# Half-job normalisation, repacked first transfers, a count per minimum and a folded last offset in a two-part attention kernel

## What was changed

Local probabilities are inverted and normalised in two halves of a job, and a turn begins its second half of transposes after the second. Every minimum counts on `maxed`, and every exponential waits for its own. The first 256 of the 768 columns of modulation weights come in one transfer with `centre`, `head_q` and the condition, `mean` comes by itself, and the first input in two parts. For the last layer, the normalisation's offset is multiplied by `w_1` and added to the MLP's bias beforehand, so that its normalisation is one operation. The last MLP's blocks are computed in another order, each in a bank of its own from the second step on. `WARM`, and all four strings of `ORDER`, are new (the strings are not shown); the warming at two turns and at one rotary stage is gone.

```diff
-WARM = [16, 2, 12, 3, 12, 12]
-WARM_TURNS = {36: 8, 37: 14}
-WARM_ROTARY = {(1, 1, 0): 12}
+WARM = [12, 2, 12, 3, 12, 12]
...
-        on_act = [("lnmats", lnmats[:], lnmats_in), ("wmod_first", wmod[:, 0:2 * D], wmod_in[:, 0:2 * D]),
-                  ("wmod_rest", wmod[:, 2 * D:], wmod_in[:, 2 * D:])]
-        on_sync = [("xT0", xT[:, 0, :], xT_in[:, 0, :]), ("w_qk", w_qk[:], qk_in), ("masks", masks[:], masks_in),
+        on_act = [("first", lnmats[:, 0:first], lnmats_in[:, 0:first]), ("wmod_rest", wmod[:], wmod_in)]
+        on_sync = [("xT0", xT[:, 0, 0:P], xT_in[:, 0, 0:P]), ("xT0_rest", xT[:, 0, P:], xT_in[:, 0, P:]),
+                   ("mean", mean, lnmats_in[:, first:]), ("w_qk", w_qk[:], qk_in), ("masks", masks[:], masks_in),
...
             if spread(s, l):
                 a, b = ps_s[:, 0, :], ps_s[:, 1, :]
-                return [[(1, 0, one(D0[s])), (1, 1, two(D0[s]))], [(0, 0, one(a)), (0, 1, two(a))],
-                        [(1, 2, one(D1[s])), (0, 2, one(b))]], one(ps_t)
+                return [[(1, 0, one(D0[s])), (1, 1, two(D0[s]))], [(1, 2, one(D1[s]))], [(0, 0, one(a))], [(0, 1, one(b))],
+                        [(0, 2, one(ps_v))]], one(ps_t)
...
+        def folds(s, n):
+            return (s, n) == (0, 2)
+        def biases(l, k):
+            return b1f[:, k:k + 1] if l == DEPTH - 1 else cols[:, l, 3 + k:4 + k]
...
                 for i in range(NC, len(JOBS)):
-                    pool.wait_ge(inverted, norms_done(i + 1))
-                    p = prob[1][:, i % NR[1], :].rearrange("p (w k) -> p w k", w=NW)
-                    nc.gpsimd.tensor_tensor(p, p, inv[1][:, i % NR[1], :].rearrange("p (w b) -> p w b", b=1).broadcast_to(
-                        p.shape), ALU.mult).then_inc(normed, 1)
-                    yield
+                    for t in range(NT):
+                        of = slice(2 * t, 2 * t + 2)
+                        pool.wait_ge(inverted, norms_done(i) + t + 1)
+                        p = prob[1][:, i % NR[1], :].rearrange("p (w k) -> p w k", w=NW)[:, of, :]
+                        nc.gpsimd.tensor_tensor(p, p, inv[1][:, i % NR[1], of].rearrange("p (w b) -> p w b", b=1).broadcast_to(
+                            p.shape), ALU.mult).then_inc(normed, 1)
+                        yield
...
-                    warm(WARM_TURNS.get(i, 0), ps_t[:, 0:T])
-                    pe.wait_ge(normed, norms_done(i + 1))
+                    pe.wait_ge(normed, norms_done(i + 1) - m)
                     for b in range(NW if a else NT + 1):
+                        if a and b == NW // 2:
+                            pe.wait_ge(normed, norms_done(i + 1))
...
+                if folds(s, n):
+                    pe.wait_ge(L["cols"], 16)
+                    pe.wait_ge(L["w_1"], 16)
+                    for k in range(2 * NHC):
+                        mm(D0[s][:, T + k:T + k + 1], w_1[:, DEPTH - 1, k // NHC, k % NHC * P:(k % NHC + 1) * P],
+                           last_offset, start=True, stop=True)
...
-                    act.wait_ge(maxed, i + 1)
                     for b in range(NW):
                         cols = slice(b * P, (b + 1) * P)
+                        act.wait_ge(maxed, exps_done(i) + b + 1)
...
-                    dve.wait_ge(exped, exps_done(i + 1))
-                    V_.reciprocal(inv[1][:, i % NR[1], :], sums[1][:, i % NR[1], :]).then_inc(inverted, 1)
-                    yield
+                    for t in range(NT):
+                        of = slice(2 * t, 2 * t + 2)
+                        dve.wait_ge(exped, exps_done(i) + 2 * t + 2)
+                        V_.reciprocal(inv[1][:, i % NR[1], of], sums[1][:, i % NR[1], of]).then_inc(inverted, 1)
+                        yield
...
+                    if n == 1 + DEPTH:
+                        V_.scalar_tensor_tensor(hT[s][:, cols], xn, g, rstd[s][:, cols], ALU.mult, ALU.mult).then_inc(S["ln_h"][s], 1)
+                        continue
                     V_.tensor_tensor(xn, xn, rstd[s][:, cols], ALU.mult).then_inc(S["ln_xn"][s], 1)
...
+                if folds(s, n):
+                    V_.tensor_tensor(b1f[:], D0[s][:, T:T + 2 * NHC], last_b1, ALU.add).then_inc(folded, 1)
```

More of the change, by code:

```diff
@@ L71, in norms_done @@
 def norms_done(i):
-    return min(i + 1, NC) // 2 + max(i - NC, 0)
+    return min(i + 1, NC) // 2 + 2 * max(i - NC, 0)
 def sums_done(i):
@@ L87 @@
     "pe": (
-        "aaaasaaasatatstbtbtvtbbtstbtbtvtbtstbtvtstaatvtstaaataaatsatatvtatatavtabatavtaatsbtaabtbsvbtbbbtabt"
-        "bvtbbvbaaaabbaabbbaasabbaaasatatabtvtavbbbbababaabbsbaabbbsbbatbbbbtbbtsvbbtsvataaabtatvatbbvabbabba"
-        "aabbbbbab"),
+        "aaaasaaasatatstbtbtvtbbtstbtbtvtstbtbtvtstaaataatstvtaaatsatatvtatatvatatbbaatvtaabtsabatsvtbbbbtbtb"
+        "vtbabvbaabaabaabbbaasabbaaasaattbatvtbvabbbababaabbsbaabbbsbabbtbbtbbbsbtvbtstvtaaaatvatbavbbbbababa"
+        "aaabbbbbbbb"),
     "act": (
-        "aaaaaaeeaeeeakeeebebkeebbbbeckebeecebkeeeceekeeeceeeekaeaaacakeaeaeaaacaakaacaaeeceebbbbbbbbaabbaabb"
-        "bbaabbeeaeaeaaabbabbaaaabbaaeebbebbbbbbbbebbeeeaeaaaabbbabbb"),
+        "aaaaaaeeeeaeekaeebebkeebbbbcekeeebeckeebeeeckeeeeceekeaeaacaakeaeeacaaaaakcaaaaeeceebbbbbbbbbaabaabb"
+        "bbaabbeeeaeaaaabbabbaaaabbaaeebbebbbbbbbbeebbeeeaaaaabbbabbb"),
     "dve": (
-        "aaammmmaramrmmmkarkmkmrmbrkmkbkmmrmbkmrkkmrmmmkrbkmkmmrmrkmkmmkmrramkmrkamkmxkraaxraxkaakaaxakmkmkrm"
-        "rmkrbkkrbkcbycbybyabbbbyabmaaamaarmmrkaxrakrxkckxacaabxaabambbbmbbmrrybbybyrbkbybkbmbmrkmckrmcrmkrak"
-        "rkckacabaabbbbabab"),
+        "aaammmmarammrmmakrkmrkmmbmkrbkkmrmmmkrbkkrmmmkmbrkmkrmmmkmkrmmkmramkrmkamkrmxarxkarakxakaaaxakkmmkrr"
+        "mrmrkrbrkkrrbckbybybcyabbybbabmaaamaarrrmmrrrkxrkxrkckaacaxbaaaxabambbbmrbrbrmrybbyrbybrbkybbmbkmrkr"
+        "mrrckrmrkcrrkmrarkckcaabaaabbabbbb"),
     "pool": (
-        "nnnnlnlnnnnnlnnlnnannaaaaaaannnnbbbbbbbbnnnnaaaaaaaannbbnbbbbbbnnnnn"),
+        "nnnlnnnlnnnnllnnnnannaaaaaaannnnnnnnbbbbbbbbnnnnnnannaaaaaaannnnbnnbbbbbbbnnnnnnnnnn"),
 }
@@ L132, in host_constants @@
     head_q = (p[:, None] // DK % QG == np.arange(QG)[None, :]) * -DK ** -0.5
-    lnmats = np.concatenate([centre, mean, head_q], axis=1).astype(np.float32)
     half = np.arange(0, DH, 2, dtype=np.float32)
@@ L151, in host_constants @@
     tables = np.concatenate([np.eye(P, dtype=np.float32), tables], axis=1)
-    return {"masks": masks, "lnmats": lnmats, "tables": np.ascontiguousarray(tables)}
+    return {"masks": masks, "centre": centre.astype(np.float32), "mean": mean.astype(np.float32),
+            "head_q": head_q.astype(np.float32), "tables": np.ascontiguousarray(tables)}
 def build(nc, xT_in, wmod_in, qk_in, wv_in, wo_a_in, wqkv_in, qks_in, wo_l_in, w1_in, w2_in, cols_in,
@@ L169, in build @@
         mask_causal, mask_local = masks[:, 0:T].bitcast(BF16), masks[:, T:].bitcast(BF16)
[L170 to L173, removed]
+        own, first = P + QG, P + QG + NS + 2 * D
+        lnmats = sb("lnmats", [P, first + P])
+        centre, mean = lnmats[:, 0:P], lnmats[:, first:]
+        head_q = lnmats[:, P:own]
+        cond = lnmats[:, own:own + NS]
+        wmod_first = lnmats[:, own + NS:first]
         tables = sb("tables", [P, P + NT * 4 * DH])
@@ L178, in build @@
         table = sb("table", [P, DEPTH, NT, 2, 2, DH])
-        wmod = sb("wmod", [P, 6 * D])
+        wmod = sb("wmod", [P, 4 * D])
         w_qk = sb("w_qk", [P, 2 * P])
@@ L187, in build @@
         cols = sb("cols", [P, DEPTH, 3 + 2 * NHC])
+        last_offset, last_b1 = cols[:, DEPTH - 1, 1:2], cols[:, DEPTH - 1, 3:]
+        b1f = sb("b1f", [P, 2 * NHC])
         bias = sb("bias", [P, 2])
@@ L212, in build @@
         ss, rn, rsq = (each(n, [P, NU, HL]) for n in ("ss", "rn", "rsq"))
-        rest_out = [x[:] for x in rstd]
+        rest_out = [x[:] for x in sq]
         flat0 = [r[:].rearrange("p u n -> p (u n)") for r in raw]
@@ L249, in build @@
         tabled = sem("tabled")
+        folded = sem("folded")
         stored = sem("stored")
@@ L412, in modulation @@
                 for j in js:
-                    last = mm(dst[:, j * NS:(j + 1) * NS], wmod[:, j * D:(j + 1) * D], silu[:, 2, :], start=True, stop=True)
+                    w = wmod_first[:, j * D:(j + 1) * D] if j < 2 else wmod[:, (j - 2) * D:(j - 1) * D]
+                    last = mm(dst[:, j * NS:(j + 1) * NS], w, silu[:, 2, :], start=True, stop=True)
                 last.then_inc(setup_pe, 1)
@@ L423, in scores @@
                     if c:
-                        pe.wait_ge(maxed, c * QUAD)
+                        pe.wait_ge(maxed, exps_done(c * QUAD))
                     need("ln_xn", s, upto(s, 0, len(pieces(s, 0)) - 1))
@@ L436, in scores @@
                     need("l_qkT", s, l * NU + (g + 1) * NT)
-                    pe.wait_ge(maxed, NC + 2 * c)
+                    pe.wait_ge(maxed, exps_done(NC + 2 * c))
                     for p in range(2):
@@ L511, in ln @@
                 for k, cols in enumerate(pieces(s, n)):
```

(36 more changed lines are left out.)

## The computation

```python
mod = (_silu(c) @ wmod).reshape(16, 6, 1, -1)
sa, ca, ga, sb, cb, gb = (mod[:, k] for k in range(6))
h = _layernorm(x) * (1 + ca) + sa
x = x + ga * attention(h, Wq, Wk, Wv, Wo)          # causal softmax, 16 heads
h = _layernorm(x) * (1 + cb) + sb
x = x + gb * ffn(h, ...)                           # two layers of the following

def _layer(x, wqkv, qs, ksc, wo, lg, lb, w1, b1, w2, b2):
    q, k, v = split(shift_token(x) @ wqkv, 3)
    q, k = rotary_xpos(l2norm(q) * qs, l2norm(k) * ksc)
    attn = softmax(where(mask, -max, q @ k.T))     # over the own window and the one before
    x = x + (attn @ v) @ wo
    h = shift_token(x)
    h = (h - mean(h)) / sqrt(var(h) + 1e-05) * lg + lb
    a, g = split(h @ w1 + b1, 2)
    return x + (a * gelu(g)) @ w2 + b2
```

## Where the time went without the edit

| what | before |
|---|---|
| median of 3 runs, us | 168.97 (168.82 to 169.03) |
| profiled execution: its own time, us | 169.07 |
| its span on the slowest core, us | 167.2 |
| TensorE products (PE) busy, us | 154.1 (92%) |
| VectorE (DVE) busy, us | 126.6 (76%) |
| ScalarE (ACT) busy, us | 122.7 (73%) |
| GpSimd (POOL) busy, us | 75.3 (45%) |
| chain that ended last | PE 72%, DVE 16%, ACT 6%, issue 3%, POOL 1% |
| granted TensorE clock, mean of the slowest core | 1.00 |

### One profiled run, no edit

How to read it: one execution, slowest core, us unless ns; L and a number is a source line. 1 busy time by engine, 2 the same in 40 slices (tenths; PEclk the granted TensorE clock), 3 DMA queues, 4 the chain that set the end, 5 groups by cost and what they waited for, 6 DMA issues and landing times.

```text
span 167.2 us, 3866 instructions; the slowest of 8 cores (166.5 to 167.2 us)
## 1 busy us (share of the span) xinstructions
PE 154.1 (92%) x1287; PEld 105.8 (63%) x1287; DVE 126.6 (76%) x469; ACT 122.7 (73%) x401; POOL 75.3 (45%) x94
## 2 busy tenths in 40 slices
PE   7999999999999999998889999997996898999993
PEld 5975456556865457876546866765852487768671
DVE  0268898798878996886987599967599969866263
ACT  3458999999998864895367998167997477864950
POOL 0003477754784888152327424555416784630000
PEclk9999999999999999999999999999999999999999
DMA  5999920000000002000001100001000020000001
GB/s 107 225 331 326 312 105 0 4 0 0 6 0 0 2 4 65 0 4 0 2 0 41 25 0 0 4 2 43 20 6 0 0 67 0 0 4 0 0 0 63
DMA packets 3250, 7.39 MB, mean 44 GB/s; under 512 B 544, under 2 KB 1696, under 8 KB 3104
## 3 DMA queue, kind: packets, MB, share of 16 engines
q1 hardware_dynamic: 2800, 6.63, 13.3%
q10 hardware_dynamic: 432, 0.53, 1.4%
HBM read 5.84 MB, written 0.26 MB: 37 GB/s over the span
## 4 chain that ended last, share of the span: by engine, by line
PE 72%; DVE 16%; ACT 6%; issue 3%; POOL 1%; DVEq 0%; ACTq 0%
PE ps_t L463 11%; PE ps_d L605 8%; PE ps_d L588 8%; PE ps_v L483 7%; DVE rots L1005 6%; PE ps_s L447 5%; PE ps_d L650 5%; PE ps_v L408 5%; PE ps_s L431 4%; PE ps_v L503 3%; PE ps_d L567 3%; DVE prob_local L885 3%; PE ps_d L522 2%; PE ps_d L633 2%; ACT squares L770 2%
## 5 line engine op out<-in xcount | busy, mean ns | idle before, releaser
L369 POOL TENSOR_TENSOR prob_causal<-prob_causal,inv_causal 128x256 f32<-128x256 f32 (+1 forms) x32 | 25.7, 826 | 25.8 <-DVE inv_causal L912 25.7
L683 ACT ACTIVATE prob_causal<-prob_causal,nmx_causal 128x128 f32<-128x128 f32 x64 | 28.3, 446 | 1.2 <-DVE nmx_causal L870 1.1
L905 DVE COPY probT<-ps_t 128x384 f32<-128x384 f32 (+1 forms) x40 | 24.3, 608 | 6.0 <-PE ps_t L463 5.5
L375 POOL TENSOR_TENSOR prob_local<-prob_local,inv_local 128x512 f32<-128x512 f32 x16 | 16.6, 1039 | 25.3 <-DVE inv_local L916 25.2
L605 PE MATMUL ps_d<-w_qkv,hs 128*128 128x512 f32 x48 | 24.8, 611 | 2.3 <-DVE rots L1005 2.2
L691 ACT ACTIVATE prob_local<-prob_local,nmx_local 128x128 f32<-128x128 f32 x64 | 24.7, 393 | 0.0
L885 DVE CUSTOM_DVE_ANT_0 prob_local<-ps_s,masks,rn 128x128 f32<-128x128 f32 x64 | 18.4, 345 | 7.7 <-PE ps_s L447 7.7
L383 POOL TENSOR_TENSOR rots<-rots 128x512 f32<-128x512 f32 x16 | 20.4, 1273 | 7.0 <-DVE rots L1005 7.0
L1005 DVE TENSOR_TENSOR rots<-ps_d,table 128x1024 f32<-128x1024 f32 x16 | 19.4, 1216 | 1.9 <-ACT squares L770 1.8
L463 PEld LDWEIGHTS ps_t<-tables,prob_causal 128*128 128x128 f32 x96 | 10.6, 140 | 11.1 <-DVE probT L905 5.6
L463 PE MATMUL ps_t<-tables,prob_causal 128*128 128x128 f32 x96 | 16.8, 284 | 0.5 <-ACT probT L702 0.4
(11 more groups left out here) (125 smaller groups left out, 323.2 us busy)
## 6 DMA issues: line engine op xcount, KB each, us to landing
w_qkv<-in_wqkv SPq DMA_DIRECT2D x1, 1536.0 KB, 13.6
vl<-vl SPq DMA_DIRECT2D x8, 128.0 KB, 2.4
w<-in_w SPq DMA_DIRECT2D x1, 768.0 KB, 15.8
w_v<-in_wv SPq DMA_DIRECT2D x1, 512.0 KB, 7.5
w_oa<-in_wo_a SPq DMA_DIRECT2D x1, 512.0 KB, 9.8
w_ol<-in_wo_l SPq DMA_DIRECT2D x1, 512.0 KB, 15.4
w<-in_w SPq DMA_DIRECT2D x1, 384.0 KB, 16.1
tables<-in_tables SPq DMA_DIRECT2D x1, 320.0 KB, 8.3
```

Source lines behind the costliest of these rows:

```text
L369: last = nc.gpsimd.tensor_tensor(p, p, inv[0][:, two, t:t + 1].broadcast_to(p.shape), ALU.mult)
L375: nc.gpsimd.tensor_tensor(p, p, inv[1][:, i % NR[1], :].rearrange("p (w b) -> p w b", b=1).broadcast_to(p.shape), ALU.mult).then_inc(norme ...
L683: A(p[:, cols], p[:, cols], ACT.Exp, scale=-1.0, bias=nmx[0][:, slot, t:t + 1], accum_out=sums[0][:, slot, t:t + 1]).then_inc(exped, 1)
L905: V_.tensor_copy(probT[m][:, i % NPT[m], :], ps_t[:, 0:n]).then_inc(kept, 1)
```

## Forecast, written ahead of the run

TensorE was taken to set the pace, busy for 154.1 of 167.2 us. The terms, -1.0 - 0.5 - 0.5 - 0.2 + 0.4, sum to -1.8 us; the forecast was 167.2 us, range 165.5 to 169.1.

## Timing with the edit

Change in run time: +1.2%.

The changed kernel takes 170.89 us (median of 4 runs, 170.55 to 171.33) against 168.92 us before (168.82 to 169.03). The ratio is 1.0118, with a 95% interval of 1.0088 to 1.0149: the change makes the kernel 1.2% slower. The span of the slowest core of the profiled execution went from 167.2 to 169.5 us.

The account below looks back on a forecast made before the run.

Parts of the forecast that it names:

- The step that failed: At the start, four warming products fewer against a larger first transfer were to give 0.2 us.
- The way to a slower kernel that was named: TensorE's clock granted lower after a last-layer wait, or VectorE's reciprocals ahead of a needed rotary product: about 170.3 us; slower 0.16.
- In the local layers: Removed warming, normalisation in halves and earlier exponentials: of some 4 us, 1.0 counted as gained, the rest as waiting that stays.
- reciprocals and folding products: 16 more reciprocals, 2.7 us of VectorE, and six small TensorE products, mostly in a wait; 0.4 us lost on the path.
- the halves: Local normalisation takes 1.05 us on GpSimd; in halves TensorE can begin after about 0.6.
- the removed warming: Warming of 1.70 us before a turn and 1.49 before last-layer rotary transposes goes; most comes back as idling.
- At the end: Last normalisation as one operation, 0.5 us, and gate blocks of the last MLP computed first, about 0.5 us.
- The last MLP's new places: In the last MLP, gate blocks computed first end the last gating's wait for the third Gelu: about 0.5 us.
- The folded offset: In the last normalisation, one operation of about 0.48 us replaces a 0.43 us product and 0.54 us scale and offset: 0.5 us.

## Afterwards

### Why the prediction was wrong

The forecast was 167.2 us (165.5 to 169.1), 0.76 for faster. The kernel takes 170.89 us and is slower. **The main cause is the repacking of the first transfers, with the four warming products that were dropped: this part alone costs 3.35 us (170.89 against 167.54 us with both put back), while all the rest of the change gains 1.43 us.** The new transfers alone, put into the kernel before, cost 2.05 us (171.05 us). The times of before, with both put back, with only the transfers put back (168.40 us) and of the changed kernel give the account:

| step | us |
|---|---|
| before (the median of its first three executions) | 168.97 |
| halves, counts, folded offset, last MLP's places, new orders | -1.43 |
| 12 first warming products for 16 | +0.86 |
| new first transfers | +2.49 |
| the changed kernel | 170.89 |

The last two terms hold for this order. With the new transfers kept and the 16 products put back, the time was 170.28 us, but its executions spread from 167.8 to 171.05 us.

**The step that failed** is the one on the start, which said that four warming products fewer against a larger first transfer give 0.2 us. It weighed only the first transfer, and that one was no loss on seven of eight cores in the profiled execution: the first product started there by 4.11 us (4.65 on core 0), against 4.25 to 4.58 before. It did not ask when the second and third would land, although the split turned data that had come first into data that comes second and third. The trace of the kernel before has a list of DMA issues that hinted at the answer (out, queue, count, KB, us from issue to landing):

```profile
w_qk<-in_qk SPq DMA_DIRECT2D x1, 128.0 KB, 4.6
wmod<-in_wmod ACTq DMA_DIRECT2D x1, 128.0 KB, 4.9
```

Both stood second on their queues and were issued at about 1.2 us, so they landed at 5.8 us and 6.1 us on that core. Before, TensorE waited for one of them on one core only (0.48 us for the weights on core 2). It needed 259 KB (131 and 128) for its first normalisation; now `mean` stands behind 128 KB of input on its queue, and 128 KB of modulation weights, needed only later, ride in front on the other. The same list for the slowest core of the changed kernel:

```profile
lnmats<-in_lnmats ACTq DMA_DIRECT2D x1, 195.0 KB, 3.1
xT<-in_xT SPq DMA_DIRECT2D x2, 64.0 KB, 4.2
...
lnmats<-in_lnmats SPq DMA_DIRECT2D x1, 64.0 KB, 6.0
```

`mean`, 64 KB in third place, was issued at 1.6 us and landed at 7.6 us, later than the 128 KB in second place had before. All eight cores of the changed kernel wait for `mean` or for the second half of the input. Where the landing falls differs by core (the second half of the input let TensorE go on between 5.3 and 6.7 us where it was waited for), and the metric takes the worst of eight. How much of the delay comes from the place on the queue and how much from the larger packet on the other queue, no run parts: with only `mean` or only the second half of the input in a transfer of its own, the packet was larger too, and both kernels stayed slower than before (170.44 and 171.66 us).

The Trainium skill, "DMA: Bandwidth & Descriptors", "Queues, rings and completion order", says that ScalarE's and SyncE's queues use the same 16 DMA engines, which take turns between them packet by packet. By that, the weights in the packet would delay the input and `mean` on the other queue; no run here shows the turns themselves or this delay by itself.

**The second half of the failed step** is what the warming was worth. Four products of 225 ns were counted as time to be saved at the start, but they also bear on when TensorE reaches its higher rate. With the old transfers and 12 products, one core of eight still ran its next twelve in 2.72 us instead of 1.47 us, with no wait for a transfer before them, and set a time of 168.40 us; with 16, none did, and it was 167.54 us. With the new transfers and 12 products, waits of 0.7 to 2.2 us follow, and six of eight cores ran the next twelve wholly or mostly at the lower rate. Compare again the two cores with the same wait: 0.11 us apart before the products, 1.85 us apart behind them.

The slowest core of the changed kernel shows both costs beside the slowest with transfers and products put back (spans 169.5 and 165.7 us, 3.8 us apart). Its variance products start at 7.69 us against 5.86, so 1.8 us are lost up to there, with the waits. From there to the first query projection it takes 4.24 us against 2.95, and from the projection to the end 157.6 us against 156.9, so 2.0 us are lost behind the waits, with a granted clock of 0.50 from 8 to 14 us. Other cores divide it otherwise, and no run fixes the rate and leaves the waits.

**The way to a slower kernel that was named** was a lower clock after a wait in the last layer, without the warming products, or new orders that put reciprocals ahead of a rotary product, for about 170.3 us. A lower rate of TensorE did cost time, but at the start; in the last layer the granted clock of the changed kernel's slowest core is 1.00, as it is from 20 us to the end. The new orders bring no net loss, for with the start put back the kernel takes 167.54 us. That 170.3 us lies near the measured time is luck.

**The gains were sized about right.** The table compares the kernel before with the changed one whose transfers and 16 products are put back, on the slowest core of each (start, us):

| milestone | before | with the start put back | gained in all |
|---|---|---|---|
| first query projection | 8.85 | 8.81 | 0.04 |
| last local scores | 140.50 | 140.27 | 0.23 |
| second step of the last inverse root (ScalarE) | 158.21 | 157.45 | 0.76 |
| first product of the last MLP | 159.79 | 158.87 | 0.92 |
| last output operation | 164.54 | 163.10 | 1.44 |

- In the local layers 1.0 us was forecast as gained and 0.4 us as lost to reciprocals and folding products, 0.6 us net. 0.72 us came (0.76 less 0.04). The local reciprocals take 4.4 us of VectorE's busy time for 32 of them against 2.6 us for 16 before, so 1.8 us more, not 2.7. The waits of TensorE show where the gain stopped. The view gives us in total, times and the longest. First before, then with the start put back:

```profile
PE ps_t L463 <- POOL prob_local L375: 1.3, 3, 0.5
...
PE ps_t L463 <- DVE probT L905: 0.4, 1, 0.4
```

```profile
PE ps_t L475 <- DVE probT L924: 2.4, 5, 1.1
```

  The turns no longer wait for GpSimd, as the halves promised; they wait for VectorE to empty their bank, 2.4 us for 0.4. On core 5 of both, TensorE's busy time fell from 154.1 to 151.7 us, and its idle time rose from 13.1 to 13.9 us. So less of the removed warming came back as waiting than forecast, but the products of the folded offset, forecast as mostly in a wait, stand in the chain of waits of the slowest core with the start put back:

```profile
87.39 1.23 PE ps_d L536 x12
```

  Halves, counts and orders are not parted from each other by any run.

- At the end 1.0 us was forecast and 0.68 us came (1.44 less 0.76). The timeline of the slowest core with the start put back:

```profile
157.37 0.87 DVE L1058 SCALAR_TENSOR_TENSOR rots<-ps_d,b1f,rots 128x256 f32<-128x256 f32 x2 [1.14 <-PE ps_d L669]
157.45 0.42 ACT L741 ACTIVATE rstd<-rstd 128x256 f32<-128x256 f32 x1
...
158.32 0.48 DVE L953 SCALAR_TENSOR_TENSOR hT<-ps_d,cols,rstd 128x256 f32<-128x256 f32 x1
...
158.87 1.55 PE L669 MATMUL ps_d<-hT,w 128*128 128x256 f32 x6
...
160.09 1.21 ACT L830 ACTIVATE rots<-ps_d,b1f 128x256 f32<-128x256 f32 x3 [0.92 <-PE ps_d L669]
...
161.12 0.59 PE L669 MATMUL ps_v<-hT,w 128*128 128x256 f32 x2
...
161.76 0.48 DVE L1058 SCALAR_TENSOR_TENSOR rots<-ps_v,b1f,rots 128x256 f32<-128x256 f32 x1
```

  The last MLP's new places gave the 0.5 us that was forecast: the three Gelus run on end, the last gating starts at 161.76, right behind its own product, and from the MLP's first product to the last output operation it is 4.23 us and not 4.75, so 0.52 us. The folded offset gave 0.16 us for 0.5. One operation of 0.48 us did replace two (0.43 and 0.54), but the root is ready at 157.87 and the operation starts at 158.32, for VectorE is still gating the other sequence until 158.24. The work was taken off a path that then ran into a busy engine.

The sum of the forecast without the start was -1.6 us, and -1.43 us was measured. The start was forecast at -0.2 and measured at +3.35 us.

### What to carry to other kernels

When a first transfer is split or repacked, list for every product of the start which transfer it waits for and the transfer's place on its queue, and read from the old profile when something at that place landed; here 64 KB in third place landed 1.5 to 1.8 us later than 128 KB in second place had. Warming products at the start can be worth more than their own time: dropping four of 225 ns cost 0.86 us here even with the old transfers. With a metric of the slowest of eight cores it is the worst core's landing that has to be covered. If an edit repacks several transfers at once, also run the larger packet by itself; without that run the pieces of this loss stay undivided. When the spans of cores with the same work spread after a change, compare them with one another first: two cores that part at one instruction are an experiment that is already made.

### What was not expected of the hardware

- Two cores with waits of 0.67 and 0.77 us, ended within 0.11 us of each other, then ran the same 12 products in 1.47 and 2.62 us. Which rate TensorE had after the first warming products differed between cores with the same program: the 12 products ran at the lower rate, wholly or in part, on six of eight cores with 12 first products and the new transfers, two of eight with 16, one of eight with 12 and the old transfers, none with 16 and the old ones, in the profiled execution of each. With 12 and the old transfers the one core had run without a wait from 1.19 us on, and was still at the lower rate at 9.5 us.
- The granted clock in the records stood at 1.00 over products of about 225 ns wherever the rate had not yet risen (four cores of the changed kernel), and at 0.50, from 8 to 14 us on core 6, where it had risen and fell again. A clock of 1.00 near the start is no proof of the higher rate.
- The landing of one and the same transfer moved by more than a microsecond between cores: in the changed kernel the second half of the first input let TensorE go on at 5.29 us on core 4 and at 6.73 us on core 6.
